# An LSTM over 16 parallel time segments: fp16 differences fed back in the fine steps, and four first places taken without h

**Profiler page.** One profiled execution on the slowest core, in us unless ns is written; L12 is line 12 of the kernel. 1 busy time (PEld: TensorE's weight loads), 2 busy tenths in 40 slices (PEclk: granted clock), 3 DMA queues, 4 the chain that ended last, 5 costly groups with the idle time before them and its releaser, 6 DMA issues.

```text
span 172.0 us, 6622 instructions; the slowest of 8 cores (168.2 to 172.0 us)
## 1 busy us (share of the span) xinstructions
PE 152.5 (89%) x2572; PEld 126.4 (74%) x2574; DVE 121.5 (71%) x617; ACT 95.0 (55%) x428; POOL 28.8 (17%) x70
## 2 busy tenths in 40 slices
PE   6189969899999999999999999999999999999980
PEld 2035536567787777899889898898888988889870
DVE  1159579998998877779676766767667676666765
ACT  3020958777778767565465454654546546364550
POOL 1154140000000000010110101101132232322222
PEclk9999999999999999999999999999999999999998
DMA  3897000000000000000000000000000010100110
GB/s 71 197 247 236 17 6 4 0 4 0 4 0 2 4 0 6 0 4 6 0 4 4 0 6 4 0 4 6 4 2 4 4 61 4 63 4 4 61 50 15
DMA packets 2486, 4.76 MB, mean 28 GB/s; under 512 B 528, under 2 KB 1040, under 8 KB 2448
## 3 DMA queue, kind: packets, MB, share of 16 engines
q1 hardware_dynamic: 2448, 4.27, 9.2%
HBM read 3.22 MB, written 1.05 MB: 25 GB/s over the span
## 4 chain that ended last, share of the span: by engine, by line
PE 52%; DVE 33%; issue 7%; ACT 7%; DVEq 0%
PE psum L566 25%; PE psum L495 16%; DVE prod L710 8%; DVE c L716 8%; DVE prod L705 7%; PE psum L488 6%; ACT sig_if L426 6%; DVE h_hi L683 4%; PE psum L558 3%; DVE xw_coarse L657 2%; ACT tanh_c L435 1%; PE psum L519 1%; DVE xw_lo L678 1%; DVE x_lo L662 1%; DVE h_lo L692 1%
## 5 line engine op out<-in xcount | busy, mean ns | idle before, releaser
L566 PE MATMUL psum<-h_hi,wh_hi 128*128 128x64 f16 x880 | 56.2, 193 | 7.0 <-DVE h_hi L683 6.9
L426 ACT ACTIVATE sig_if<-psum 128x128 f32<-128x128 f32 x110 | 30.9, 281 | 42.4 <-PE psum L566 42.1
L566 PEld LDWEIGHTS psum<-h_hi,wh_hi 128*128 128x128 f16 x880 | 41.1, 97 | 12.7 <-DVE h_hi L683 12.5
L566 PE MATMUL psum<-h_hi,wh_lo 128*128 128x64 f16 x576 | 46.4, 192 | 0.0
L705 DVE TENSOR_TENSOR prod<-sig_if,c 128x64 f32<-128x64 f32 x110 | 24.7, 224 | 26.3 <-ACT sig_if L426 26.2
L566 PE MATMUL psum<-h_lo,wh_hi 128*128 128x64 f16 x576 | 36.4, 194 | 0.1
L435 ACT ACTIVATE tanh_c<-c 128x64 f32<-128x64 f32 x110 | 26.1, 254 | 16.0 <-DVE c L716 7.8
L346 POOL TENSOR_TENSOR h_f<-sig_o,tanh_c 128x64 f32<-128x64 f32 x37 | 13.3, 360 | 116.3 <-ACT tanh_c L435 116.3
L566 PEld LDWEIGHTS psum<-h_hi,wh_lo 128*128 128x128 f16 x576 | 31.5, 97 | 0.0
L558 PE MATMUL psum<-xw_hi,eye_scaled 128*128 128x192 f32 (+1 forms) x108 | 29.8, 309 | 0.0
L683 DVE SCALAR_TENSOR_TENSOR h_hi<-sig_o,tanh_c 128x64 f16<-128x64 f32 x108 | 22.9, 226 | 9.5 <-ACT tanh_c L435 9.5
(11 more groups left out here) (80 smaller groups left out, 167.0 us busy)
## 6 DMA issues: line engine op xcount, KB each, us to landing
wx_raw<-Wx SPq DMA_DIRECT2D x2, 512.0 KB, 8.1
x_sb<-x SPq DMA_DIRECT2D x2, 512.0 KB, 8.7
wh_raw<-Wh SPq DMA_DIRECT2D x4, 256.0 KB, 8.7
y<-y_sb SPq DMA_DIRECT2D x3, 256.0 KB, 2.5
y<-y_sb SPq DMA_DIRECT2D x1, 128.0 KB, 2.2
y<-y_sb SPq DMA_DIRECT2D x2, 64.0 KB, 1.7
eye_sb<-eye SPq DMA_DIRECT2D x1, 64.0 KB, 7.7
bias_sb<-bias SPq DMA_DIRECT2D x1, 4.0 KB, 8.1
```

The source lines that it names most:

```text
L426: nc.scalar.activation(sig_if[:, m].rearrange("p f c -> p (f c)"), gate_psum(m)[:, 0:2 * COLS], ACT.Sigmoid, scale=unscale).then_inc(s_sig ...
L566: done = nc.tensor.matmul(gate_psum(bank)[:, at * COLS:(at + 1) * COLS], weights[:, k, r], state[:, k, start:start + COLS], start=False, s ...
```

**Starting point.**

| | before |
|---|---|
| time, median of 3 runs (lowest to highest) | 173.55 us (173.31 to 173.76) |
| profiled execution, its own time | 173.8 us |
| its span, slowest core (all cores) | 172.0 us (168.2 to 172.0) |
| PE / PEld / DVE / ACT / POOL busy | 152.5 / 126.4 / 121.5 / 95.0 / 28.8 us |
| chain that ended last, by engine | PE 52%, DVE 33%, issue 7%, ACT 7% |
| PE busy from 87 to 152 us (fine steps) | 60.56 of 65.00 us, granted clock 1.00 |
| PE busy from 24 to 53 us (coarse steps) | 27.04 of 29.00 us, granted clock 1.00 |
| seven projection products of a coarse step, in the chain | 1.71 us |
| one c update (128x64) on VectorE, mean of 110 | 221 ns |

**Computes.**

```python
# x (32, 256, 256), h0 = cond_1024 (32, 256), Wx and Wh (256, 1024), b (1024), all float32
xW = einsum('ntd,dg->ntg', x, Wx) + b
def step((h, c), xw_t):
    a = xw_t + h @ Wh
    i, f, o = sigmoid(a[:, :H]), sigmoid(a[:, H:2*H]), sigmoid(a[:, 2*H:3*H])
    g = tanh(a[:, 3*H:])
    c = f * c + i * g
    h = o * tanh(c)
    return (h, c), h
y = x + swapaxes(scan(step, (h0, zeros), swapaxes(xW, 0, 1)), 0, 1)
```

**Change tried.** A fine step no longer splits h into two parts. Each place keeps an fp16 estimate h_hat of its scaled h from the sweep before (ScalarE renews it), and VectorE forms the fp16 difference delta = h - h_hat. The products of both weight parts with h_hat (32 matmuls) are issued with the injection of the next step; after delta is there, 16 matmuls with it follow. From the third sweep on the gates alternate between two sets of three PSUM banks. The first fine step after coarse ones takes h_hat directly. VectorE now makes the fp32 h of both blocks (GpSimd made one), and in the last sweep takes the largest delta, which joins the comparison at the end. The first sweep starts at place 8 with four places in which h is left out of the gates: ScalarE takes the gates of all four from the x projection, VectorE carries c through them, and 53 steps in line remain in place of 56. The projection products and the copies of the coarse projection are distributed anew.

```diff
+AHEAD = 3
+PLAN = [(HALF + AHEAD, SEG_LEN), (0, 3 * SEG_LEN // 4), (0, 0), (0, 0)]
...
-STEP_PRODUCTS = [0,0]+[4]*4+[7]*9+[6]*5+[3]
+STEP_PRODUCTS = [0, 6, 4, 6, 0] + [8] * 4 + [7] * 8 + [4] * 2
...
+        kind = GENERAL_STEP if general else COARSE_STEP if place < plan[n][1] else DELTA_STEP
+        if kind == DELTA_STEP and steps[-1].coarse:
+            kind = DIRECT_STEP
+        steps.append(Step(t0 + at, sweep0 + n, place, kind, place == plan[n][0] and sweep0 + n > 0, n == len(plan) - 1))
...
-COPIES = {"act": [(0, WHOLE), (1, WHOLE), (4, FEW), (2, WHOLE), (5, FEW), (7, FEW), (6, REST_OF_HALF), (5, REST_OF_HALF), (3, REST_OF_HALF)],
-          "dve": [(3, FEW), (6, FEW), (7, REST_OF_HALF), (4, REST_OF_HALF)]}
+COPIES = {"act": [(0, WHOLE), (1, WHOLE), (2, WHOLE), (4, REST_OF_HALF), (5, REST_OF_HALF), (4, FEW), (5, FEW)],
+          "dve": [(3, WHOLE), (6, WHOLE), (7, WHOLE)]}
...
-COARSE_FROM = {1: (range(REGIONS), FEW), HALF // 2: (range(REGIONS), REST_OF_HALF), HALF: (LATER_COARSE, WHOLE)}
+COARSE_FROM = {1: (range(REGIONS), REST_OF_HALF), SWEEP_1: (LATER_COARSE, WHOLE), SWEEP_1 + HALF: (range(REGIONS), FEW)}
...
+        h_hat = sb("h_hat", [P, SEG_LEN, BLOCKS, ROWS + COLS], F16)
+        delta = sb("delta", [P, SEG_LEN, BLOCKS, ROWS + COLS], F16)
...
# GpSimd
-                    if s.fine:
-                        pool.wait_ge(s_tanh_c[0], s.t + 1)
-                        nc.gpsimd.tensor_tensor(h_of[:, 0], sig_o[:, 0], tanh_c[:, 0], ALU.mult).then_inc(s_h[0], 1)
...
# ScalarE
+            def renew(s):
+                for m in range(BLOCKS):
+                    act.wait_ge(s_h[m], s.h_count)
+                nc.scalar.activation(h_hat[:, s.place, :, ROWS:ROWS + COLS], h_f32[s.sweep % 2][:, s.place], ACT.Copy,
+                                     scale=H_SCALE).then_inc(s_hat, 1)
...
+            for m in range(BLOCKS):
+                first_gate(first_if[:, m, 0], R_IFG[m][0], ACT.Sigmoid)
+                first_gate(first_if[:, m, 1, 1:], R_IFG[m][1], ACT.Sigmoid, first=1).then_inc(s_sig_if[m], 1)
+                first_gate(first_g[:, m], R_IFG[m][2], ACT.Tanh).then_inc(s_tanh_g[m], 1)
+            for m in range(BLOCKS):
+                done = first_gate(sig_o[:, m:m + 1], R_O[m], ACT.Sigmoid, first=AHEAD)
+            done.then_inc(s_sig_o, 1)
...
+            cut_coarse(4, REST_OF_HALF)
+            cut_coarse(5, REST_OF_HALF)
...
# TensorE
+                if s.kind == DELTA_STEP and MAIN[s.t - 1].hat_needed:
+                    pe.wait_ge(s_hat, MAIN[s.t - 1].hat_needed)
+                last_user = s.t - 2 if ALL_FULL + 2 <= s.t < len(MAIN) else s.t - 1
                 for bank, regions in enumerate((*R_IFG, R_O)):
 
-                    pe.wait_ge(s_sig_o if regions is R_O else s_tanh_g[bank], s.t)
+                    if s.t != ALL_FULL + 1:
+                        pe.wait_ge(s_sig_o if regions is R_O else s_tanh_g[bank], last_user + 1)
                     for n, (eye_part, part) in enumerate(parts):
-                        nc.tensor.matmul(gate_psum(bank)[:, 0:len(regions) * COLS], eye_part[:, :],
+                        nc.tensor.matmul(gate_psum(s, bank)[:, 0:len(regions) * COLS], eye_part[:, :],
                                          part[:, s.place, regions[0]:regions[-1] + 1].rearrange("p r c -> p (r c)"),
                                          start=(n == 0), stop=False, skip_group_check=True)
+                    if s.kind == DELTA_STEP:
+                        for k in range(BLOCKS):
+                            for weights in (wh_hi, wh_lo):
+                                gates(s, bank, k, weights, h_hat[:, (s.place - 1) % SEG_LEN])
...
+            def recur(s, bank, k):
+                if s.kind == DELTA_STEP:
+                    return gates(s, bank, k, wh_hi, delta[:, (s.place - 1) % SEG_LEN])
+                done = gates(s, bank, k, wh_hi, h_hat[:, (s.place - 1) % SEG_LEN])
+                return done if s.coarse else gates(s, bank, k, wh_lo, h_hat[:, (s.place - 1) % SEG_LEN])
+            def run(steps):
+                for s in steps:
+                    t = s.t
+                    pe.wait_ge(s_hi[0], t)
+                    recur(s, IFG0, 0)
+                    recur(s, IFG1, 0)
+                    pe.wait_ge(s_hi[1], t)
+                    recur(s, IFG0, 1).then_inc(s_ifg[0], 1)
+                    recur(s, IFG1, 1).then_inc(s_ifg[1], 1)
+                    recur(s, O, 0)
+                    recur(s, O, 1).then_inc(s_o, 1)
+                    if t == 1:
+                        pe.wait_ge(s_tanh_g[0], t + 1)
+                        keep_warm(BRIDGE[0])
+                    for tile, kind, k in products_of(t):
+                        project(tile, kind, k)
+                    if s is not MAIN[-1]:
+                        inject(MAIN[t + 1])
...
-                    done = high(s, IFG0, 1)
-                    if not s.coarse:
-                        gates(s, IFG1, 1, wh_hi, h_hi)
-                        pe.wait_ge(s_lo[0], t - FIRST_FINE)
-                        low(s, IFG0, 0)
-                        pe.wait_ge(s_lo[1], t - FIRST_FINE)
-                        done = low(s, IFG0, 1)
-                    done.then_inc(s_ifg[0], 1)
-                    if s.coarse:
-                        done = high(s, IFG1, 1)
-                    else:
-                        gates(s, IFG1, 1, wh_lo, h_hi)
-                        low(s, IFG1, 0)
-                        done = low(s, IFG1, 1)
-                    done.then_inc(s_ifg[1], 1)
...
# VectorE
+            def full_h(s, m):
+                dve.wait_ge(s_tanh_c[m], s.t + 1)
+                nc.vector.tensor_tensor(h_f32[s.sweep % 2][:, s.place, m], sig_o[:, m], tanh_c[:, m], ALU.mult).then_inc(s_h[m], 1)
+            def fresh_h(s, m):
+                dve.wait_ge(s_tanh_c[m], s.t + 1)
+                nc.vector.scalar_tensor_tensor(own(h_hat[:, s.place], m), sig_o[:, m], H_SCALE, tanh_c[:, m],
+                                               ALU.mult, ALU.mult).then_inc(s_hi[m], 1)
+            def delta_h(s, m):
+                dve.wait_ge(s_h[m], s.h_count)
+                nc.vector.scalar_tensor_tensor(own(delta[:, s.place], m), h_f32[s.sweep % 2][:, s.place, m], H_SCALE,
+                                               own(h_hat[:, s.place], m), ALU.mult, ALU.subtract).then_inc(s_hi[m], 1)
+            def largest_delta(s):
+                chunk = s.place // DELTA_CHUNK
+                for m in range(BLOCKS):
+                    dve.wait_ge(s_hi[m], s.t + 1)
+                nc.vector.tensor_reduce(delta_max[:, chunk:chunk + 1],
+                                        delta[:, chunk * DELTA_CHUNK:s.place + 1].rearrange("p l m c -> p (l m c)"),
+                                        AX_X, ALU.max, apply_absolute_value=True).then_inc(s_delta_max, 1)
...
-                    if s.coarse:
-                        enter(1)
-                        next_c(0)
-                    else:
-                        next_c(0)
-                        enter(1)
+                    enter(1)
+                    next_c(0)
...
+                    if s.fresh:
+                        fresh_h(s, 0)
+                        fresh_h(s, 1)
+                    else:
+                        full_h(s, 0)
+                        full_h(s, 1)
+                        if s.hat_needed:
+                            dve.wait_ge(s_hat, s.hat_needed)
+                        delta_h(s, 0)
+                        delta_h(s, 1)
+                    if s.last and (s.place % DELTA_CHUNK == DELTA_CHUNK - 1 or s.place == SEG_LEN - 2):
+                        largest_delta(s)
...
+                nc.vector.tensor_tensor(first_prod[:, m], first_if[:, m, 0], first_g[:, m], ALU.mult).then_inc(s_first, 1)
+            def first_place(place):
+                before = first_prod[:, :, 0] if place == 1 else first_c[:, :]
+                dve.wait_ge(s_first, 2 * place)
+                nc.vector.tensor_tensor(first_kept[:, :], first_if[:, :, 1, place], before, ALU.mult).then_inc(s_first, 1)
+                dve.wait_ge(s_first, 2 * place + 1)
+                if place < AHEAD:
+                    nc.vector.tensor_tensor(first_c[:, :], first_kept[:, :], first_prod[:, :, place], ALU.add).then_inc(s_first, 1)
+                else:
+                    for m in range(BLOCKS):
+                        nc.vector.tensor_tensor(own(c, m), first_kept[:, m], first_prod[:, m, place], ALU.add).then_inc(s_c[m], 1)
...
             largest(1, 0)
-            dve.wait_ge(s_zero, 3)
-            first_c(0)
+            dve.wait_ge(s_zero, 5)
+            first_entering(0)
+            first_entering(1)
+            for place in range(1, AHEAD + 1):
+                first_place(place)
             largest(1, 1)
             dve.wait_ge(s_wmax, W_PIECES + 1)
             nc.vector.tensor_reduce(w_max[:, :], w_max_of[:, :], AX_X, ALU.max).then_inc(s_wmax, 1)
             dve.wait_ge(s_wmax, W_PIECES + 2)
```

(189 more changed lines are left out.)

47 lines of the change are left out of this document (18 added, 29 removed).

**Estimate beforehand.** In the fine steps the recurrence itself was taken to set the pace. Sum: 173.55 - 8.1 (fine steps) - 2.1 (start and coarse steps) + 1.2 (first delta steps, pending projections) + 0.3 (tail) = 164.8 us, range 160.5 to 169.

**Outcome.** New time over old: 1.0507, so slower.

| | before | after |
|---|---|---|
| time, median (lowest to highest) | 173.56 us (173.31 to 173.76, 4 runs) | 181.9 us (180.79 to 183.27, 4 runs) |
| ratio to before, 95% interval | | 1.0507 (1.0445 to 1.0569) |
| profiled execution, its own time | 173.8 us | 181.65 us |
| its span, slowest core | 172.0 us | 179.8 us |
| granted clock, mean of each core | 0.988 to 0.998 | 0.934 to 0.959 |

A forecast was written before the change was run, and what follows sets the result against it.

The forecast's parts named there:

- a delta step: Fine steps: 2.16 us of a coarse step plus 0.28 for a pair of VectorE operations, 2.44 us instead of 2.68.
- TensorE's unchanged load: Each fine step: 48 matmuls in 1.42 us and six injections in 0.73, 2.15 us, fitting with 0.29 us to spare.
- 8.1: Fine steps: us saved by 34 steps at 0.24 us less each.
- 1.2 for its first steps: Fine steps: us lost to three delta steps before there are two bank sets, and to projections still pending.
- 0.3 for the tail: End of the kernel: the tail was to add 0.3 us.
- the later start: Start: scale search 3 us later, whole-tile copies 1.7 more; first step moves from 23.68 to about 28.4 us.
- the rest: Start: whole-tile copies were to add 1.7 us beside the later scale search.
- the coarse steps: From first step to fine steps: 47.5 us becomes 40.6, three steps fewer; with the start, 2.1 us saved.
- the clock's place: Start and every step: TensorE's idle time there could halve its granted clock; the strongest way to be slower, slower 0.05.
- 183 us for ten steps at the half: Slower case: at half clock 2.15 us of TensorE work become 4.3; ten such steps make about 183 us; slower 0.05.

The follow-up runs named there:

- run 75: Not a run number: 75 counts projection products in the run of the changed kernel without the four first places and new distribution, 167.16 us.

**Why the prediction was wrong.**

The forecast was 164.8 us, faster. The kernel took 181.9 us, slower. The main cause lies in one half of the change: leaving h out of the first four places, with the rearrangement of copies and projections that goes with it, cost 14.7 us, more than the 6.4 us that the differences in the fine steps win. With that half undone and the fine steps kept, the kernel took 167.16 us, 4.1% less than before.

- Right: a delta step was put at 2.44 us, by adding two VectorE operations to the 2.16 us of an undisturbed coarse step. It took 2.45 us, and 2.50 in the last sweep, against 2.66 to 2.68 before. That TensorE's unchanged load of about 2.15 us a step fits beside it, once the gates have two sets of banks, held as well. In sum the fine half was to save 6.6 us (8.1, less 1.2 for its first steps and 0.3 for the tail). Alone it saved 6.4, of which 5.7 lie behind the first fine step's first sigmoid in the profiles.
- Right in size: the later start. The first matmuls of step 1 were forecast at 28.4 us and stood at 29.04, against 23.68 before. The scale search came 3.9 us later instead of 3, the rest took 1.5 us more instead of 1.7.
- Wrong: the coarse steps. They were put at 40.6 us from the first matmul to the first fine one, by taking three of them away from 47.5 us and packing the same projections tighter. They took 79.81 - 29.04 = 50.8 us. The 6.9 us taken off amount to three whole steps of 2.3 us, as if the projections beside them cost nothing elsewhere; and the forecast had no term for what TensorE's work waits for, and did not ask in which step each such thing would be ready now. The change moved three of them to the last possible step: two copies of the other half's coarse projection ahead of step 5 (a wait of 3.04 us), the last piece of the weights' low part in step 12 (2.3 us), and the last low part of the projection ahead of step 21 (2.6 us). The last lies in the fine steps, where only 1.2 us had been set aside: from the first fine matmul to the last step's first sigmoid they took 94.4 us, where the forecast comes to 95.25 - 8.1 + 1.2 = 88.4. Of these 6.0 us, 4.1 are step 20, the step with that wait (6.60 us instead of 2.45).
- Wrong: the clock's place. A fall to 1.2 GHz was named as the way to be slower, and blamed on the idle start and on the 0.3 us that a delta step leaves. In the start it did fall: TensorE was busy for 0.88 us from 20 to 24 us, and the granted clock was 0.65 from 24 to 28 us. The 0.3 us of a delta step did not lower it; there the granted clock is 1.00. It fell behind the three long waits instead, which the forecast did not have. That its 183 us for ten steps at the half is near the 181.9 measured is chance. Behind the first wait eight projection products took 3.35 us instead of 1.93. The Trainium skill, page "TensorE: Matmul & The Clock Gate", section "HAM oscillation — how this bites in real kernels", describes a kernel in which waits throttle TensorE, so that the work behind each starts slow. The trace agrees here on the slowest core: the granted clock is 0.50 to 0.55 behind the waits, 1.00 in them and later.

What each part was worth, by runs in this order: forming the weights' low part one step earlier alone gave 178.23 us, 3.7 less. Finishing the last projections a step earlier as well gave 175.46, 2.8 less again. Keeping TensorE busy with multiplications of ones in the start and ahead of step 5 then gave 172.56, another 2.9. In the changed kernel itself, filling all three waits in this way, with the waits left in place, gave 177.27: 4.6 us of the loss were the clock behind these waits alone.

The last 5.4 us between 172.56 and 167.16 can be placed by the steps of those two traces, and by them alone. The run with the four first places starts its first step where the other has its fourth, 1.8 us earlier: all that dropping three steps gains over the longer start. It loses 3.2 us up to step 6 (step 4 with its wait, which no run removed, takes 4.28 us instead of 2.43, step 1 3.54 instead of 2.63), and 3.4 us from there to step 20: 40.8 us for 14 steps instead of 37.4. In these 14 steps it makes 88 projection products and the other run 75, by the lists in the two kernels, and 13 products at about 0.24 us (seven took 1.71) are 3.2 us. TensorE was already busy for 27.04 of 29.00 us in the coarse part before; removing a step there removes its own 0.7 us of matmuls and injection, while the 1.7 us of projections beside it only move. By that reading of the profile before, three steps give about 3 x 0.7 = 2.1 us, and, had all of the 1.96 us of idle time gone too, about 4 us, not the 6.9 us that were forecast. No run tried to win the last 5.4 us back, so how far another order would is open.

**What to carry to other kernels.**

When a change drops steps of a loop that also carries background work, count what stays: if the engine that does the background work is busy nearly all the time, a dropped step saves little more than its own share. For everything produced in the background, write down the step in which it is made and the step in which it is first needed, before and after; where the two now coincide, price the wait, and the slower clock behind it. Time the halves of a change that has two: here one won 4% and the other hid it.

**What the runs showed of the hardware.**

- The same wait does not lower the clock on every core of an execution. In the profiled run of the changed kernel core 0 waited 3.04 us ahead of step 5, just as core 5, the slowest, whose granted clock was then 0.55. On core 0 the wait ended at 37.22 us, and the clock stayed up in it and behind it (us from and to, length, each engine's busy us and instructions, the granted clock third from the end):

```profile
36.00:40.00 4.00, 2.78 (x30) 2.32 (x31) 2.72 (x11) 1.37 (x8) 0.00 (x0) 1.00 0.02 4
40.00:42.00 2.00, 2.00 (x26) 1.75 (x24) 1.68 (x9) 1.23 (x8) 0.00 (x0) 1.00 0.00 0
```

- The clock fell late here: on the slowest core, after the wait of 2.3 us in step 12, which ended at 64.56 us, the granted clock was still 1.00 from 64 to 66 us and 0.53 from 66 to 69. The loss by the clock is not seen in the wait, but in the steps behind it.
